# DeepFM with gated field transforms on one core: sixteen-tile bodies, 27 single-row fields, Gram setup by transposes and an own last tile

## The diff under test

- The loop body of all engines but VectorE has sixteen tiles instead of two. Tiles 0, 3, 6, 9 and 12 of a body fetch one field by single rows, the other eleven fetch two: 27 fields per sixteen tiles, where it was 24.
- The first two tiles are no longer fetched and gathered by code of their own ahead of the loops; the loops begin with them. The staged list of offsets has four parts per body, each loaded again when it is used up.
- Each of the two fields has a table tensor of its own, so no base is added to the offsets. The field offsets come by a transfer of their own, ahead of the constants.
- The Gram matrices are made of the ungated transforms, gated by VectorE, transposed by TensorE and copied. The broadcasts of the gate row and of `bt` to all partitions are gone; sums over `bt` come from matmuls with a matrix of ones.
- The last tile computes the hidden layers of the tile before earlier, applies its first affine ahead of the last sums, and TensorE multiplies the identity while it would wait.

```diff
-HW_FIRST = F - 2
-HW_FIELDS = ((F - 1,), (F - 2, F - 1))
+HW_SHORT = (0, 3, 6, 9, 12)
+HW_FIELDS = tuple((F - 1,) if u in HW_SHORT else (F - 2, F - 1) for u in range(16))
+BODY = len(HW_FIELDS)
+STAGES = 4
+PER_STAGE = BODY // STAGES
+WARM_AFFINE, WARM_RELU = 6, 3
...
+        def fetch_tile(eng, name, q, u):
+
+            fs = HW_FIELDS[u]
+            n = HALF * len(fs)
+            blocks = -(-n // REGS)
+            for b in range(blocks):
+                js = range(n * b // blocks, n * (b + 1) // blocks)
+                at = stage_at(u) + js[0]
+                regs = [eng.alloc_register(f"{name}_{u}_{j}") for j in js]
+                eng.load(regs, stage[q][u // PER_STAGE][0:1, at:at + len(js)])
+                for j, reg in zip(js, regs):
+                    f, p = fs[j // HALF], q * HALF + j % HALF
+                    col = f % 2 * EW
+                    first = eng.snap(reg, donate=True, min_val=0, max_val=HW_BYTES - ROW_BYTES)
+                    eng.dma_start(rows[p:p + 1, u % 2, f // 2, col:col + EW].bitcast(U8),
+                                  hw_bytes[f][bass.ds(first, ROW_BYTES)].unsqueeze(0)).then_inc(hw_rows_in[u], 16)
+
+        def fetch_bodies(eng, name, q):
+
+            for s in range(STAGES):
+                load_stage(eng, q, 0, s)
+            with eng.Fori(0, BODIES) as i:
+                for s in range(STAGES):
+
+                    eng.wait_ge(stage_in[q][s], i * 16 + 16)
+                    eng.sem_inc(fetches_begun, 1)
+                    for u in range(PER_STAGE * s, PER_STAGE * (s + 1)):
+
+                        eng.wait_ge(gather_ready, i * (BODY * CHUNKS) + (u + 1) * CHUNKS)
+                        eng.sem_inc(fetches_begun, 1)
+                        fetch_tile(eng, name, q, u)
+                    load_stage(eng, q, i + 1, s)
...
-            with pool.Fori(0, TILES // 2 - 1) as i:
-                for slot in range(2):
+            with pool.Fori(0, BODIES) as i:
+                for u in range(BODY):
                     for c in range(CHUNKS):
 
 
-                        pool.wait_ge(gather_ready, i * (2 * CHUNKS) + slot * CHUNKS + c + 1)
+                        pool.wait_ge(gather_ready, i * (BODY * CHUNKS) + (u * CHUNKS + c + 1))
                         pool.sem_inc(gathers_begun, 1)
-                        gather(slot, c)
+                        gather(u, c)
...
+            def warm(n):
+
+                for _ in range(n):
+                    nc.tensor.matmul(x_ps[0][:, 0, :], identity, identity, start=True, stop=True)
+
+            def last_tile(body, u):
+
+                t, slot = body * BODY + u, u % 2
+                transpose_rows(body, u, 0)
+                multiply(t, slot, 0)
+                transpose_z(t - 1, 0)
+                transpose_rows(body, u, 1)
+                hidden(t - 1, 0)
+                multiply(t, slot, 1)
+                transpose_rows(body, u, 2)
+                transpose_z(t - 1, 1)
+                multiply(t, slot, 2)
+                hidden(t - 1, 1)
+                transpose_rows(body, u, 3)
+                multiply(t, slot, 3)
+                transpose_rows(body, u, 4)
+                multiply(t, slot, 4)
+                warm(WARM_AFFINE)
+                transpose_z(t, 0)
+                warm(WARM_RELU)
+                hidden(t, 0)
+                warm(WARM_AFFINE)
+                transpose_z(t, 1)
+                warm(WARM_RELU)
+                hidden(t, 1)
...
-            with pe.Fori(0, PAIR_LOOPS) as i:
-                tile(i * 2 + 1, 1, i + 1)
-                tile(i * 2 + 2, 0, i + 2)
-            tile(TILES - 1, 1, TILES // 2)
-            for layer in range(2):
-                transpose_z(TILES - 1, layer)
-                hidden(TILES - 1, layer)
+            with pe.Fori(0, BODIES - 1) as i:
+                for u in range(1, BODY):
+                    tile(i, u)
+                tile(i + 1, 0)
+            for u in range(1, BODY - 1):
+                tile(BODIES - 1, u)
+            last_tile(BODIES - 1, BODY - 1)
...
+            def last_tile(t, slot):
...
+                scale_x(t, slot, 4)
+                leave(t, slot, 3)
+                dve.wait_ge(chunk_multiplied, (t + 1) * CHUNKS)
+                affine_1(t, slot)
+                leave(t, slot, CHUNKS - 1)
+                relu(t, 0)
+                affine_2(t)
+                relu(t, 1)
+                finish(t, slot)
...
             act.dma_start(const_sb[:, :], consts).then_inc(const_in, 16)
-            act.dma_start(gated_wt[:, :], gate_row.partition_broadcast(P)).then_inc(gate_row_in, 16)
-            act.dma_start(bt_sb[:, :], bt.partition_broadcast(P)).then_inc(bt_in, 16)
```

More of the change, by code:

```diff
@@ L27, with stage_at, deepfm_kernel @@
 BN_INV = 1.0 / (1.0 + 1e-05) ** 0.5
-REGS = 32
 SP_Q, ACT_Q = 0, 1
 HALF = P // 2
-HW_FIRST = F - 2
-HW_FIELDS = ((F - 1,), (F - 2, F - 1))
-HW_LIST = [(slot, f) for slot in range(2) for f in HW_FIELDS[slot]]
-HW_N = len(HW_LIST) * HALF
+HW_SHORT = (0, 3, 6, 9, 12)
[3 more added lines that the diff above has]
+PER_STAGE = BODY // STAGES
+STAGE_ROWS = HALF * max(sum(len(fs) for fs in HW_FIELDS[PER_STAGE * s:PER_STAGE * (s + 1)]) for s in range(STAGES))
+HW_N = 2 * STAGES * STAGE_ROWS
+REGS = 32
 ROW_BYTES = 4 * EW
 LIN, TSQ, SSQ, MLP, PARTS = 0, CHUNKS, 2 * CHUNKS, 2 * CHUNKS + 1, 2 * CHUNKS + 2
-C_ID, C_OFF, C_COEF, C_HW, C_END = 0, P, P + F, P + F + PARTS, P + F + PARTS + 2 * HW_N
+C_ID, C_COEF, C_END = 0, P, P + PARTS
+WARM_AFFINE, WARM_RELU = 6, 3
 def fields_of(c):
     return range(CF * c, min(CF * (c + 1), F))
-def deepfm_kernel(nc, table, hw_table, rx, rx_hw, consts, gate, gate_row, w1, wt, bt, bt_col, w2, w3, gain, bias, beta,
+def stage_at(u):
+    return HALF * sum(len(HW_FIELDS[v]) for v in range(u // PER_STAGE * PER_STAGE, u))
+def deepfm_kernel(nc, table, hw_table_37, hw_table_38, rx, rx_hw, field_offsets, consts, gate, w1, wt, bt_col, w2, w3, gain, bias, beta,
                   wout, scalars, hw_index, out):
@@ L53, in deepfm_kernel @@
     PAIR_LOOPS = (TILES - 2) // 2
-    HW_PAIRS = rx_hw.shape[0]
-    HW_BYTES = hw_table.shape[0] * ROW_BYTES
-    assert TILES % 2 == 0 and TILES >= 6 and HW_PAIRS == TILES // 2 + 1
+    BODIES = TILES // BODY
+    HW_BYTES = hw_table_38.shape[0] * ROW_BYTES
+    assert TILES % BODY == 0 and BODY % 2 == 0 and BODIES >= 2 and rx_hw.shape[0] == BODIES + 1
     ctx = ExitStack()
@@ L72, in deepfm_kernel @@
         rows = sb("rows", [P, 2, PAIRS, 2 * EW])
+        offsets = sb("offsets", [P, F])
         const_sb = sb("const_sb", [P, C_END])
[L74 to L77, removed]
+        hw_offset = sb("hw_offset", [BODIES + 1, HW_N], I32)
+        stage = [[sb(f"stage{q}_{s}", [1, STAGE_ROWS], I32) for s in range(STAGES)] for q in range(2)]
         gate_raw = sb("gate_raw", [P, PAIRS])
@@ L82, in deepfm_kernel @@
         wt_sb = sb("wt_sb", [P, PAIRS, P])
-        gated_wt = sb("gated_wt", [P, PAIRS * P])
-        bt_sb = sb("bt_sb", [P, FP * E])
+        gated_gram = sb("gated_gram", [P, PAIRS, P])
+        ones = sb("ones", [P, P])
         bt_col_sb = sb("bt_col_sb", [P, PAIRS])
+        bt_sum = sb("bt_sum", [P, 1])
+        bt_by_o = sb("bt_by_o", [P, E])
+        bt_square = sb("bt_square", [P, PAIRS])
         bt_norm = sb("bt_norm", [P, 1])
@@ L112, in deepfm_kernel @@
         zT_ps = pb("zT_ps", [P, HK, P])
+        gram_banks = (q_ps[0].ap(), q_ps[1].ap(), h_ps[0].ap().rearrange("p (j n) -> p j n", j=CP),
+                      h_ps[1].ap().rearrange("p (j n) -> p j n", j=CP),
+                      y_ps.ap().rearrange("p (j n) -> p j n", j=CP))
         identity = const_sb[:, C_ID:C_ID + P]
-        offsets = const_sb[:, C_OFF:C_OFF + F]
         coefs = const_sb[:, C_COEF:C_COEF + PARTS]
-        hw_base = const_sb[0:HW_PAIRS, C_HW:C_HW + 2 * HW_N]
-        hw_bytes = hw_table.rearrange("v e -> (v e)").bitcast(U8)
+        hw_bytes = {f: one.rearrange("v e -> (v e)").bitcast(U8)
+                    for f, one in ((F - 2, hw_table_37), (F - 1, hw_table_38))}
         first_idx_in = sem("first_idx_in")
+        offsets_in = sem("offsets_in")
         const_in = sem("const_in")
@@ L133, in deepfm_kernel @@
         hw_index_out = sem("hw_index_out")
-        stage_in = [sem(f"stage_in{q}") for q in range(2)]
-        rows_in = [[sem(f"rows_in{s}_{c}") for c in range(CHUNKS)] for s in range(2)]
-        hw_rows_in = [[sem(f"hw_rows_in{s}_{f}") for f in HW_FIELDS[s]] for s in range(2)]
+        stage_in = [[sem(f"stage_in{q}_{s}") for s in range(STAGES)] for q in range(2)]
+        rows_in = [[sem(f"rows_in{s}_{c}") for c in range(CHUNKS - 1)] for s in range(2)]
+        last_rows_in = [sem(f"last_rows_in{u}") for u in range(BODY)]
+        hw_rows_in = [sem(f"hw_rows_in{u}") for u in range(BODY)]
         stored = sem("stored")
-        first_index = sem("first_index")
         pads_zeroed = sem("pads_zeroed")
@@ L143, in deepfm_kernel @@
         gate_done = sem("gate_done")
-        gate_row_sig = sem("gate_row_sig")
```

(174 more changed lines are left out.)

47 lines of the change are left out of this document (11 added, 36 removed).

## The program it belongs to

```python
idx = x + OFFSETS[None, :]
sv = sigmoid(sparse_var * 15.0)
sv = where(sv > 0.001, sv, 0.0)
embed_x = emb_table[idx] * sv                             # 16384 x 39 x 64
trans = einsum('bfi,foi->bfo', embed_x, Wt) + bt
sum_f = trans.sum(axis=1)
fm = 0.5 * sum(sum_f * sum_f - (trans * trans).sum(axis=1), axis=-1, keepdims=True)
lin = lin_table[idx].sum(axis=1) + lin_bias
h = embed_x.reshape(B, -1)
for W, b, g, be in layers:                                # 2496 -> 400 -> 400 -> 400
    h = relu((h @ W + b) * (BN_INV * g) + be)
return sigmoid(squeeze(lin + fm + h @ Wout + bout, axis=1))
```

## Baseline

| what | value |
|---|---|
| median of 3 runs | 6040.05 us |
| profiled execution | 6053.27 us, its span 6051.5 us |
| TensorE matmul busy | 4496.3 us (74%) |
| VectorE busy | 1781.0 us (29%) |
| GpSimd busy | 4547.5 us (75%) in 4804 instructions |
| single-row transfers on each of the two queues | 12288 |
| mean granted TensorE clock | 0.876 of full speed |

### Profiler output for the unedited kernel

The page is one execution under the profiler, slowest core; times in us unless marked ns, Lnnn a source line. Parts: engine busy times, 40 slices in busy tenths (PEclk is TensorE's granted clock), DMA queues, the critical chain, the costliest instruction groups (busy, mean ns, idle before and its releaser), DMA issues.

```text
span 6051.5 us, 100061 instructions
## 1 busy us (share of the span) xinstructions
PE 4496.3 (74%) x15952; PEld 2721.8 (45%) x15952; DVE 1781.0 (29%) x5145; ACT 4.1 (0%) x4; POOL 4547.5 (75%) x4804
## 2 busy tenths in 40 slices
PE   5777777777777777777777777777777777777777
PEld 3444444444444444444444444444444444444444
DVE  2332223232222222322322223222222222222222
ACT  0000000000000000000000000000000000000000
POOL 7777777777777777777777777777777777777775
PEclk8989888888888888888888888888888888888888
DMA  4222222212222222222222222222222222222221
GB/s 126 29 29 29 29 28 29 29 29 29 29 29 29 28 29 28 29 29 28 29 29 28 29 29 29 29 29 29 28 29 29 29 29 29 29 29 28 29 29 23
DMA packets 209283, 187.05 MB, mean 31 GB/s; under 512 B 126944, under 2 KB 130820, under 8 KB 208132
## 3 DMA queue, kind: packets, MB, share of 16 engines
q0 software_dynamic: 153600, 160.05, 16.7%
q10 hardware_dynamic: 26678, 9.53, 2.5%
q1 hardware_dynamic: 28366, 12.20, 2.4%
HBM read 181.21 MB, written 0.17 MB: 30 GB/s over the span
## 4 chain that ended last, share of the span: by engine, by line
POOL 70%; issue 24%; DMA 2%; PE 2%; ACTq 1%; DVE 1%; POOLq 1%; SPq 1%; DVEq 0%; ACT 0%
POOL rows L238 70%; DMA rows<-table,index 2%; ACTq L184 1%; PE x_ps L272 1%; PE h_ps L282 1%; DVE xT L363 0%; PE y_ps L299 0%; SPq L203 0%; DVE q_ps L369 0%; DMA hw_index<-hw_offset 0%; POOLq L254 0%; ACTq L179 0%; POOLq L255 0%; PE q_ps L284 0%; DMA rows<-hw_table 0%
## 5 line engine op out<-in xcount | busy, mean ns | idle before, releaser
L238 POOL DMA_INDIRECT rows<-table,index x4800 | 4547.3, 947 | 1471.1 <-issue 1456.1
L282 PE MATMUL h_ps<-w_sb,xT 128*128 128x465 f32 x5120 | 2824.2, 637 | 161.0 <-DVE xT L363 158.2
L284 PEld LDWEIGHTS q_ps<-wt_sb,xT 128*128 128x128 f32 x5120 | 1081.4, 211 | 1225.0 <-issue 1225.0
L363 DVE TENSOR_TENSOR xT<-x_ps,gate_sb 128x512 f32<-128x512 f32 x640 | 442.8, 692 | 3703.7 <-PE x_ps L272 3663.2
L272 PE MATMUL x_ps<-const_sb,rows 128*128 128x128 f32 x2560 | 488.7, 322 | 1357.7 <-DMA rows<-table,index 1288.5
L282 PEld LDWEIGHTS h_ps<-w_sb,xT 128*128 128x128 f32 x5120 | 913.8, 219 | 352.3 <-issue 165.0
L284 PE MATMUL q_ps<-wt_sb,xT 128*128 128x128 f32 x5120 | 1058.5, 291 | 0.0
L272 PEld LDWEIGHTS x_ps<-const_sb,rows 128*128 128x128 f32 x2560 | 325.1, 160 | 1446.3 <-DMA rows<-table,index 1376.0
L299 PE MATMUL y_ps<-w_sb,hT 100*128 100x400 f32 x2048 | 815.4, 546 | 1.6 <-DVE hT L414 1.6
L299 PEld LDWEIGHTS y_ps<-w_sb,hT 100*128 100x128 f32 x2048 | 408.1, 210 | 266.5 <-issue 73.3
L369 DVE SCALAR_TENSOR_TENSOR q_ps<-q_ps,rows 128x512 f32<-128x512 f32 x640 | 441.4, 690 | 1.6 <-PE q_ps L284 1.6
(11 more groups left out here) (46 smaller groups left out, 259.0 us busy)
## 6 DMA issues: line engine op xcount, KB each, us to landing
rows<-hw_table SPq DMA_DIRECT2D x12288, 0.3 KB
rows<-hw_table ACTq DMA_DIRECT2D x12288, 0.3 KB
rows<-table,index POOLq DMA_INDIRECT x4800, 3.4
w_sb<-w SPq DMA_DIRECT2D x5, 928.0 KB, 27.3
rx_sb<-rx SPq DMA_DIRECT2D x1, 2457.0 KB, 25.9
gated_wt<-gate_row ACTq DMA_DIRECT2D x1, 1280.0 KB, 7.3
bt_sb<-bt ACTq DMA_DIRECT2D x1, 1280.0 KB, 11.9
wt_sb<-wt SPq DMA_DIRECT2D x1, 1280.0 KB, 14.3
```

The source lines that it names most:

```text
L238: pool.indirect_dma_start(rows[:, slot, f // 2, f % 2 * EW:(f % 2 + 1) * EW], None, table, bass.IndirectOffsetOnAxis(ap=index[:, slot, f:f ...
L282: nc.tensor.matmul(h_ps[slot][:, 0:H2], xT[:, buf, j, :], w1_sb[:, k, :], start=(k == 0), stop=(k == PAIRS - 1))
L284: last = nc.tensor.matmul(q_ps[buf][:, j, :], xT[:, buf, j, :], wt_sb[:, k, :], start=True, stop=True)
L363: nc.vector.tensor_tensor(xT[:, buf, :, :], x_ps[buf][:, :, :], g, ALU.mult).then_inc(xT_ready, 1)
```

## Measured

Change in run time: -0.42%.

The changed kernel takes 6012.92 us, the median of 6 runs (6011.16 to 6016.91); the kernel before takes 6039.2 us beside it (6038.09 to 6040.91). The ratio is 0.9958, 95% interval 0.9945 to 0.9970: 26 us faster, where 39.5 us were forecast. The time lies 0.9 us above the forecast range of 5989 to 6012 us.

A forecast was written before the change was run, and what follows sets the result against it. The prediction took GpSimd's back-to-back issue of indirect gathers, 1.252 us each, to bound the kernel. Its terms summed as 6040 - 30 (gathers) - 8 (end) - 1.5 (start) = 6000.5 us; it predicted 6000 us, range 5989 to 6012 us.

The forecast's parts named there:

- keep about a tenth spare: Single-row queues, per sixteen-tile body: 1728 rows at 0.385 us take 664 us, against 747 us of gathers.
- 24 gathers at 1.249 us: Steady part on GpSimd: 24 gathers fewer at a forecast 1.252 us each save 30.0 us, all on the path.
- The end without the lateness: Last tile: warm hidden layers 5.3 us, earlier hidden layer about 1.7, affine ahead of the sums 1.0; about 8 us saved.
- The start: Kernel start: fewer weight transfers may shorten stretched gathers, worth 1 to 3 us, counted as 1.5 us.
- The risk that the forecast named: Larger loop bodies: row issue slows above 0.432 us and outlasts gathers; at 0.45 us about 6300 us; chance of slower 0.05.

## Review

### Why the prediction was wrong by 12 us, and where it was right

**The main cause.** The forecast counted gathers and the end of the kernel, and both moved as said; what it missed is that three more fields by single rows fill one DMA engine, so that the last rows land late and the end begins some 13 us late. With one of the two single-row fields given back to the gathers in the last three tiles alone the kernel took 6002.24 us against 6011.81 us of the changed kernel on the same chip, though it has 3 gathers (3.7 us) more.

**The step that failed: that the single-row queues "keep about a tenth spare".** It rested on an issue time of 0.385 us a row. Two things were wrong with it. The 0.385 us came from 128 rows on SyncE's queue in 49.22 us between two waits, and this leaves out the first of their four loads of the registers, about 2.2 us each in the traces: with it a row takes 0.40 us, and 7% are spare. And the issue of a transfer is not its landing: whether the engine that moves the rows keeps up was never asked. The changed kernel issues a row every 0.428 us on ScalarE's queue, where the gathers leave 0.432 us; with 28 fields, where the single rows set the time (6199.97 us), it is 0.426 us. So at 27 fields ScalarE's queue had a hundredth or two to spare and not a tenth. SyncE's queue still waited 228 us in all for freed slots.

**Why one engine.** In the changed kernel 15 of 16 parts of a chunk's gathers are in 1.58 us after the last issue and the rest after 15.04 us; with 24 fields in the otherwise same kernel the rest is in after 4.12 us. The single rows of both queues are about as late: a row's packet ends 12.5 and 12.7 us after its issue, against 1.4 and 1.6 us before the change and 1.9 and 2.0 us with 24 fields. One full engine that both queues and a sixteenth of each gather share fits all of this. The runs with fewer rows show that it is the rows that make the gathers late; that they do it through one engine is read from the traces and was not run apart. The Trainium skill, "DMA: Bandwidth & Descriptors", section "Why a DMA increments its semaphore by 16 and not by 1", says that a transfer issued from SyncE or ScalarE is divided over k engines, the largest number up to 16 that divides both sides' slowest dimension above 1, and that these are the lowest-numbered k. The same section of the Trainium skill gives k = 1 for a transfer of one element; a row is issued here as one element of 260 bytes, so by it the engine is the same each time, for either queue. The trace agrees: each row is one packet of 260 bytes and one of 4 bytes, and one sixteenth of each gather comes some 13 us after the other fifteen. Which of the sixteen engines it is, no trace here shows.

The profile before the change held the warning: 4.9% of sixteen engines for the two single-row queues is 78% of one engine, and with 16.7% for its part of the gathers 95%; by the same estimate 27 fields instead of 24 multiply the first by 1.125 and give 105%.

**Why it did not cost more.** A late sixteenth holds up a chunk's transposes by some 13 us, but GpSimd gathers into the other slot meanwhile. Before the change a freed chunk lay 67 to 72 us on average until its next gather, and 54 to 56 us after it (tiles 20 to 117), so GpSimd waited only 2.1 us for freed slots in 4709 gathers. Only behind the last gather is there nothing to hide it: 38.6 us from there to the end, against 25.1 us with 24 fields. With 28 fields this slack was 8 to 18 us on average and under 1 us at the least, and GpSimd waited 165 us.

**The terms that were right.** 24 gathers at 1.249 us: 30.0 us. The end without the lateness: 25.1 us after the last gather with 24 fields, 24.1 and 27.1 us in two executions with one field given back in the last three tiles, against 31.5 and 32.6 us in the old order, so 4.4 to 8.5 us where 8 were forecast. Most of it comes in the last two hidden layers, 2.95 us each instead of 5.70 and 5.27 us: 5.1 us. Their clock in the windows (us, busy and count of TensorE, weight loads, VectorE, ScalarE and GpSimd, then granted clock, DMA share and GB/s), before:

```profile
6032.30:6038.00 5.70, 5.68 (x8) 2.53 (x8) 0.00 (x0) 0.00 (x0) 0.00 (x0) 0.50 0.00 0
```

and after:

```profile
5996.10:5999.10 3.00, 2.98 (x10) 1.82 (x11) 0.00 (x0) 0.00 (x0) 0.00 (x0) 1.00 0.00 0
```

Eight matmuls run at half clock (1.2 GHz) after a wait of TensorE for VectorE, and at the full 2.4 GHz where matmuls by the identity filled that wait. How much of the end is due to these and how much to the new order of the last tile was read from the traces and not run apart.

**The term that was too small.** The start gave about 4 us instead of 1.5: the stretched gathers fell from 6.5 to 2.6 us of excess and the first began 0.3 us earlier.

The ledger, with the middle of 4.4 to 8.5 us for the end: 30.0 + 4 + 6.5 - 13.3 = 27 us faster; measured are 26.3 us (6039.2 to 6012.92) and, in a second set of runs, 27.3 us (6039.12 to 6011.81). The risk that the forecast named, single rows that outlast the gathers, was the right one and in the right place: the 0.428 us a row stayed one hundredth below the 0.432 us at which it would set the time, and the price of coming so near to it was left out.

### What to carry to other kernels

Ask of every small transfer which DMA engine moves it: a share of sixteen engines that looks like 5% can be one engine at 78%, and a gather that is spread over all sixteen then waits for that one (here it was complete after 15.0 us instead of 3.5). An issue rate is only half of a queue's capacity; look for the last landing as well, and leave room: here the full engine cost next to nothing for 5970 us and 13.3 us at the end, where nothing was left to hide it. Where work is moved from a bound engine to a side path, the last pieces may stay on the bound engine: giving back three fields at the very end made this kernel 9.6 us faster.

### What the runs showed that was not expected

GpSimd's gather pitch has two levels, 1.249 and 1.252 us, held through a whole execution. The old order without other change of its gathers shows both: 200 to 5800 us of the trace of before, then of the kernel with two table tensors alone.

```profile
L238 POOL DMA_INDIRECT rows<-table,index x4474 | 4232.4, 946 | 1367.8 <-issue 1358.0 <-DVE index L386 9.8
```

```profile
L239 POOL DMA_INDIRECT rows<-table,index x4484 | 4231.4, 944 | 1369.8 <-issue 1359.2 <-DVE index L387 10.7
```

(4232.4 + 1367.8) / 4474 = 1.2517 and (4231.4 + 1369.8) / 4484 = 1.2491 us; over 4800 gathers that is 12.5 us, half of what the change gains. On one chip the same kernel before took 6039.7 us once and 6051.3 to 6053.7 us in 18 further runs. What sets the level was not found. It is also open whether the 0.427 us a row is the engine's own limit or that of the issue with the engine's queue full; with 27 and with 28 fields the rows land 12.5 to 12.7 us after their issue. Spreading the rows over more engines was not tried.
